# Sorted experts of layer 1: buffers for rows and weights, and the order of their loads

## The edit

There are eight row buffers in place of three and four weight buffers in place of three. The rows of six tiles are asked for ahead of the loop. In the loop the load of weights (three tiles ahead) stands in front of the load of rows (six tiles ahead). The computation is the same.

```diff
-        W = 3
+        W, R = 4, 8
         w = [sb(f"w{i}", [P, 3, DF]) for i in range(W)]
-        xr = [sb(f"xr{i}", [P, H, P + 1]) for i in range(3)]
+        xr = [sb(f"xr{i}", [P, H, P + 1]) for i in range(R)]
...
             def rows(j):
-                if j >= 3:
-                    sp.wait_ge(y_out[(j - 3) % 2], 16 * H * ((j - 3) // 2 + 1))
-                sp.dma_start(xr[j % 3][:, :, :], d["sorted"][j * TILE1:(j + 1) * TILE1, :].rearrange("(i p) c -> p i c", p=P))\
-                    .then_inc(xr_in[j % 3], 16)
+                if j >= R:
+                    sp.wait_ge(y_out[j % 2], 16 * H * ((j - R) // 2 + 1))
+                sp.dma_start(xr[j % R][:, :, :], d["sorted"][j * TILE1:(j + 1) * TILE1, :].rearrange("(i p) c -> p i c", p=P))\
+                    .then_inc(xr_in[j % R], 16)
 
             for j in range(W):
                 weights(j)
             sp.wait_ge(spread, 16 * TOPK2 * NT)
+            lead = R - 2
+            for j in range(lead):
+                rows(j)
             for j in range(TILES1):
-                rows(j)
-                if j >= W:
-                    weights(j)
+                if W <= j + W - 1 < TILES1:
+                    weights(j + W - 1)
+                if j + lead < TILES1:
+                    rows(j + lead)
```

More of the change, by code:

```diff
@@ L2306, in experts1 @@
         tail = [sb(f"tail{i}", [P, NB, P]) for i in range(2)]
-        w_in, xr_in = [sem(f"w_in{i}") for i in range(W)], [sem(f"xr_in{i}") for i in range(3)]
+        w_in, xr_in = [sem(f"w_in{i}") for i in range(W)], [sem(f"xr_in{i}") for i in range(R)]
         spread, y_out = sem("spread"), [sem(f"y_out{i}") for i in range(2)]
@@ L2326, in _ @@
                 for i in range(H):
-                    ids = xr[j % 3][:, i, P:P + 1].bitcast(mybir.dt.uint32)
+                    ids = xr[j % R][:, i, P:P + 1].bitcast(mybir.dt.uint32)
                     nc.gpsimd.indirect_dma_start(
@@ L2373, in turn @@
             def turn(j):
-                pe.wait_ge(xr_in[j % 3], 16 * (j // 3 + 1))
+                pe.wait_ge(xr_in[j % R], 16 * (j // R + 1))
                 after(pe, xT_ready, j - 1)
                 for i in range(H):
-                    last = nc.tensor.transpose(x_ps[j % 2][:, i * P:(i + 1) * P], xr[j % 3][:, i, 0:P], st["ident"][:, :])
+                    last = nc.tensor.transpose(x_ps[j % 2][:, i * P:(i + 1) * P], xr[j % R][:, i, 0:P], st["ident"][:, :])
                 last.then_inc(xT_done, 1)
```

## What the kernel has to compute

```python
def _L1_ffn_ref(x, gate_W, W_gate, W_up, W_down):
    B, T, D = x.shape                      # 8, 512, 128
    xf = x.reshape(B * T, D)
    logits = xf @ gate_W.T
    pi = _sinkhorn(-logits)
    _, top_idx = jax.lax.top_k(pi, TOP_K)  # TOP_K = 2
    g = jnp.einsum('nd,efd->enf', xf, W_gate)
    u = jnp.einsum('nd,efd->enf', xf, W_up)
    y = jnp.einsum('enf,edf->end', jax.nn.silu(g) * u, W_down)
    n_ar = jnp.arange(xf.shape[0])
    out = jnp.zeros_like(xf)
    for k in range(TOP_K):
        out = out + y[top_idx[:, k], n_ar] * pi[:, k:k + 1]
    return out.reshape(B, T, D)
...
    g = _silu(_L1_ffn_ref(xn, ...))
    x = x + s * g
```

## Where the time went without the edit

| what | value |
|---|---|
| time of the profiled execution, its span | 4226.62 us, 4224.9 us |
| mean granted TensorE clock over the span, as a share of full speed | 0.764 |
| end of the scatter of rows to `sorted`, first transpose of a tile | about 3595 us, 3596.7 us |
| last transposes of a tile, last down matmuls | 4141.7 us, 4150 us |
| loads of rows and of weights | 39 of 129 KB, 39 of 768 KB |
| 3600 to 3700 us: PE, DVE, ACT, POOL busy | 55.9, 14.6, 13.7, 11.5 us of 100 |

### One profiled run, no edit

How to read it: one execution, slowest core, us unless ns; L and a number is a source line. 1 busy time by engine, 2 the same in 40 slices (tenths; PEclk the granted TensorE clock), 3 DMA queues, 4 the chain that set the end, 5 groups by cost and what they waited for, 6 DMA issues and landing times. The chain is left out here.

```text
span 4224.9 us, 46524 instructions
## 1 busy us (share of the span) xinstructions
PE 2747.4 (65%) x16137; PEld 1745.2 (41%) x16137; DVE 1918.7 (45%) x3619; ACT 1367.1 (32%) x2816; POOL 724.5 (17%) x956
## 2 busy tenths in 40 slices
PE   2368879999999626999944559898344310555552
PEld 1134435555555323444433338788222210444441
DVE  3378766666666443333335558122555561111113
ACT  2246645555555422333343320000333220111111
POOL 1222115555555200000000000000100005111110
PEclk7679989999999858999955555667566555777776
DMA  1121100000000020000021123310000301222222
GB/s 57 53 54 36 42 26 3 4 4 4 4 4 1 19 66 19 13 14 5 0 63 39 48 73 101 84 45 15 4 0 0 90 0 61 66 70 70 70 70 83
DMA packets 186183, 156.25 MB, mean 37 GB/s; under 512 B 54426, under 2 KB 166797, under 8 KB 185565
## 3 DMA queue, kind: packets, MB, share of 16 engines
q1 hardware_dynamic: 177242, 142.53, 12.0%
q0 software_dynamic: 4544, 9.35, 0.7%
q10 hardware_dynamic: 4224, 2.10, 0.2%
HBM read 111.86 MB, written 47.22 MB: 38 GB/s over the span
## 5 line engine op out<-in xcount | busy, mean ns | idle before, releaser
L2447 DVE TENSOR_TENSOR f_act<-f_silu,f_gu 128x256 f32<-128x256 f32 x156 | 65.7, 421 | 568.6 <-ACT f_silu L2426 568.4
L1276 DVE TENSOR_TENSOR x_hg<-x_h,x_g_ps 128x512 f32<-128x512 f32 x248 | 170.7, 688 | 329.6 <-PE x_y_ps L1221 296.8
L938 ACT ACTIVATE a_p<-a_s_ps,a_nmax 128x512 f32<-128x512 f32 (+3 forms) x512 | 268.1, 542 | 129.1 <-DVE a_nmax L854 129.1
L854 DVE TENSOR_REDUCE a_nmax<-a_s_ps 128x2 f32<-128x1024 f32 (+3 forms) x256 | 205.1, 822 | 170.0 <-PE a_s_ps L755 166.5
L1261 ACT ACTIVATE x_h<-x_h_ps,x_w 128x512 f32<-128x512 f32 x256 | 175.8, 687 | 324.1 <-PE x_g_ps L1217 296.2
L1213 PE MATMUL x_h_ps<-x_anT,x_w 128*128 128x512 f32 x512 | 263.6, 598 | 25.3 <-DMA x_gT<-gT_d 24.7
L912 POOL TENSOR_SCALAR a_p<-a_p,a_rden 128x512 f32<-128x512 f32 (+3 forms) x512 | 263.9, 536 | 12.1 <-DVE a_rden L861 11.9
L2377 PE MATMUL f_x<-ident,f_xr 128*128 128x128 f32 x78 | 26.3, 443 | 350.5 <-DMA f_xr<-sorted_d 350.5
L1221 PE MATMUL x_y_ps<-x_hg,x_w 128*128 128x512 f32 x496 | 253.1, 592 | 0.0
L554 DVE TENSOR_REDUCE a_shift<-a_s_ps 128x2 f32<-128x1024 f32 (+3 forms) x256 | 202.1, 820 | 53.9 <-PE a_s_ps L461 51.8
L2426 ACT ACTIVATE f_silu<-f_gu 128x256 f32<-128x256 f32 x156 | 59.9, 384 | 487.7 <-PE f_gu L2389 485.2
(11 more groups left out here) (433 smaller groups left out, 5901.6 us busy)
## 6 DMA issues: line engine op xcount, KB each, us to landing
f_w<-in_wgud SPq DMA_DIRECT2D x39, 768.0 KB
l_band<-in_fir_long SPq DMA_DIRECT2D x16, 768.0 KB
parts_d<-p_parts SPq DMA_DIRECT2D x16, 384.0 KB, 2.5
a_qs<-parts_d SPq DMA_DIRECT2D x96, 64.0 KB
a_ks<-parts_d SPq DMA_DIRECT2D x96, 64.0 KB
sorted_d<-in_fill SPq DMA_DIRECT2D x1, 5031.0 KB
f_xr<-sorted_d SPq DMA_DIRECT2D x39, 129.0 KB
x_w<-in_w SPq DMA_DIRECT2D x8, 514.0 KB
```

The source lines that it names most:

```text
L854: last = nc.vector.tensor_reduce(nmax[g % 4][:, 2 * at:2 * at + 2], s_ps[g % 2][:, :, c:c + width(i)], AX.X, ALU.max, negate=True)
L938: last = nc.scalar.activation(p[g % 4][:, h, c:c + width(i)], s_ps[g % 2][:, h, c:c + width(i)], ACT.Exp, bias=nmax[g % 4][:, col], accum_ ...
L1276: nc.vector.tensor_tensor(hg[q][:, :], h[q][:, :], g_ps[q][:, :], ALU.mult).then_inc(hg_ready, 1)
```

## On the chip

Faster: a run takes 7.7% less time than it did.

| kernel | median, us | runs | ratio to before, 95% interval |
|---|---|---|---|
| before | 4222.68 | 4218.39 to 4224.21, 4 runs | |
| after | 3893.75 | 3892.36 to 3900.62, 4 runs | 0.9226 (0.9210 to 0.9242) |

The kernel is 329 us faster. The span of the profiled executions went from 4224.9 to 3891.5 us, 333.4 us less. Before this stage nothing moved: the first tile's transposes start at 3596.02 us instead of 3596.7. Behind it nothing moved either: the time from the first load of the final sum to the end is 59.6 us before (4165.26 to 4224.9) and 60.1 us after (3831.41 to 3891.5). So the whole gain lies in the loop over the 39 tiles. (The table of before has 4150 us for the last down matmuls; that is too early, the last down product ended at 4159.5 us.)

What follows compares the result with a forecast made beforehand. The prediction took TensorE to be bound by the rows' round trip; the loop falls from 554 to about 230 us, saving some 320 us, about 70 of them clock, giving 3906 us, 8 times in 10 between 3888 and 3945 us.

Steps and rivals of the forecast that it cites:

- The wait falls away: In the tile loop, eight buffers and a lead of six remove TensorE's wait for rows: 7.0 us times 36, about 251 us.
- The clock comes back: In the tile loop, idleness halves TensorE's clock at each tile's start (mean 0.72); full clock saves about 70 us.
- The new pace: In the tile loop, TensorE needs 5.9 us per tile at full clock, so the 39 tiles take about 230 us.
- The old length of the loop: Before the change, 554 us pass from the first transpose to the last down product.
- What comes next in line: Per tile, transfers of 1.04 MB take 2.6 us and GpSimd's two scatters about 2.5 us; neither reaches 5.9 us.
- The ways to slower or to half of the gain: Clock stays at half: 11.5 us per tile, near 4095 us; slow transfers, weights delaying rows: 16.3 us, about 4270 us.

## Afterwards

### Why the prediction was right, and where its sizes were off

**The main cause.** There were too few row buffers. The result of a tile is scattered by token numbers that lie in its row buffer, so the buffer is free only once the scatter has landed. With three buffers the rows of the next tile but one could only be asked for after the scatter of the tile just computed: from the end of a down product over VectorE's copy, two indirect DMAs and a row load back to TensorE took 8.2 us (3623.3 to 3631.5 us), and only one piece of 0.87 us was hidden in it. The end of that chain in the kernel before (start, length in us, what):

```profile
3625.21 0.34 DVE f_yr L2440
3625.55 0.27 issue
3625.82 0.96 POOL y_d L2328
3626.77 0.31 issue
3627.08 2.23 DMA y_d<-f_yr,f_xr
3629.30 0.02 issue
3629.32 2.16 DMA f_xr<-sorted_d
```

The landing of the second scatter and the row load are 4.4 of the 8.2 us. Another 1.9 us pass before the copy starts, as in VectorE's program the product of the next piece stands in front of it (it ends at 3625.2 us); no run moves the copy ahead of it. The cause is shown by two runs: eight row buffers alone, with all else as before, took 3896.07 us (whole change 3893.75, the kernel before 4225.31 beside it), and all the rest of the change with three row buffers took 4224.29 us.

**The wait falls away: right, a little small.** The prediction took 7.0 us of idleness for 36 tiles, 251 us. The stretch behind that number ends at 4140 us and holds 35 waits, 7.17 us each; the 36th ends at 4141.6 us. TensorE's waits for rows behind the first tile are 350.5 - 92.2 = 258.3 us before and none after. The prediction gave as the reason that a row load then waits for a scatter of two tiles ago; in the kernel after SyncE waited for scatters 1.0 us in all ahead of its row loads.

**The clock comes back: right.** The prediction put about 70 us down to it, as the first pieces after each gap ran at 1.2 GHz. In the kernel before, two matmul records of gate and up took 1.06 us behind a gap (at 3618.91 us) and 0.59 us later in the same tile (at 3623.74 us). The loop is 333.2 us shorter; without the 258.3 us of waiting 74.9 us remain, 2.1 us per tile. They are in the matmuls themselves. The loop before and the loop after (us, busy us and records of PE, its weight loads, DVE, ACT, POOL; granted clock, DMA share, GB/s):

```profile
3596.00:4160.00 564.00, 302.95 (x1326) 250.21 (x1326) 78.79 (x195) 71.68 (x196) 72.84 (x76) 0.73 0.21 68
```

```profile
3596.00:3826.00 230.00, 228.37 (x1326) 190.09 (x1326) 78.75 (x195) 71.56 (x196) 72.94 (x76) 0.99 0.50 163
```

The same 1326 matmul records kept TensorE busy for 74.6 us less, while the other engines' work stayed the same. Measured by itself, with the gap filled by needless matmuls and the waits left in place, the kernel took 4156.82 us, 68.5 us less than before, at a granted clock of 1.00 in place of 0.73; its loop alone was 65.1 us shorter. There a tile takes 13.2 us, 7.4 us more than the 5.8 us of the gapless loop, where the gap before was 7.2 us. That 0.2 us per tile is most of what is missing to 74.9 us (an estimate from these periods).

The Trainium skill has it in "TensorE: Matmul & The Clock Gate", Part 1: "the default state is throttled, and activity releases the throttle". In this loop the trace agrees, with 0.50 in the 96 us ahead of it, in which TensorE works 3.64 us, and 1.00 in it. Elsewhere in these kernels being busy was not enough: from 2535 to 2640 us, in an earlier stage that the change doesn't touch, TensorE shows busy for 100.55 of 105 us at a granted clock of 0.50, before and after, and no run here shows why. The section of the Trainium skill's same page on the oscillation of the clock describes a loop in which a wait for a DMA in every tile makes every next tile start cold; the trace agrees, with the 1.06 us behind a gap against 0.59 us.

**The new pace: right within 2%.** The prediction had 5.9 us per tile and the loop in about 230 us; measured are 5.80 us and 229.6 us (3596.0 to 3825.6). That the second number fits so well is partly luck: 39 tiles of 5.80 us are 226.2 us, and the other 3.4 us lie at the start and the end of the loop, for which the sum had no term.

**The old length of the loop: the step that was off.** The prediction said that 554 us pass from the first transpose to the last down product. Its end was taken from a stretch of the trace that stops at 4150 us, and the last two down products lie behind that. The last one:

```profile
4157.47 2.05 PE L2397 MATMUL f_y<-f_w,f_act 128*128 128x128 f32 x16 [0.93 <-DVE f_act L2447]
```

This row is of the timeline of the kernel before. The loop took 4159.5 - 3596.7 = 562.8 us, so the saving is 562.8 - 229.6 = 333.2 us and not some 320. Of the 12 us between the 3906 us forecast and the 3893.75 us measured this is 8.8 us; most of the rest is that 554 - 230 = 324 us was rounded to some 320.

**What comes next in line: right, with one term small.** The prediction gave 2.6 us of transfers per tile and 2.5 us of GpSimd, both under the 5.9 us of TensorE. GpSimd issues its scatters 1.27 us apart, 2.5 us per tile. The DMA engines are busy 0.56 of the time, 3.2 us per tile, and move 185 GB/s, about 330 GB/s of busy time: the mixture of weights, rows of 516 bytes and scatters of 512 bytes does not reach the 407 GB/s of the weights alone. Which part of it costs the most isn't shown. It is still far under 5.8 us.

**The ways to slower or to half of the gain.** The prediction had about 4095 us for a clock that stays at half and about 4270 us for transfers so slow that the weights hold the rows back. Both numbers come, to within 3 us, from 36 tiles of 15 us each and not from the 554 us of the forecast; worked out from the forecast they would be about 4124 and 4312 us, and the forecast worked out their way would be 3896 us. Neither case came: the clock didn't stay at half, and the transfers didn't stay at 73 GB/s: they moved 185 GB/s without a matmul waiting for them. That low figure was what the loop asked for, not what the queues can do. Placing the weights in front of the rows held nothing back: with three row buffers and this order the time was that of before.

**The depth isn't needed.** With four row buffers and nothing else the kernel took 3926.35 us, 299 us less than the kernel before measured beside it, where eight gave 329. The round trip of 8.1 us is longer than one tile of 5.8 us and a piece of 0.87 us. Two tiles would hide it by far (2 x 5.8 + 0.87 = 12.5 us), so by this estimate five buffers should suffice; no run has five.

### What to carry to other kernels

Find out how long a buffer is held, down to its last reader: here that was an indirect DMA out, which used the indices beside the rows, and not the matmul. Then compare the round trip from its release to its next use with the computation that is hidden in it. Each further buffer hides one more tile, until the round trip is covered; here going from four to eight still gave 30 us, and the order of the loads gave nothing. Where the gaps of TensorE are long enough to show a granted clock under 1.00, their removal is worth more than their length: here 258 us of waiting gave 333 us.

### What the runs showed of the hardware

- Needless work made a kernel faster. 7.07 us of matmuls into an unread bank in each of 36 gaps took 68.5 us off, since the work behind the gaps ran at 2.4 GHz instead of 1.2 (granted clock 1.00 instead of 0.73).
- The clock didn't fall in every gap. With four row buffers TensorE stood idle for 28.3 us in 22 gaps (1.09, 1.92 and 1.69 us in three of them) and the granted clock was 0.99 over 230 us; with three it stood idle 7.2 us in every tile and had 0.73.
- TensorE can be busy and still have half the clock: 100.55 us busy of 105 at a granted clock of 0.50, from 2535 to 2640 us, where the experts' loop had 1.00. The runs don't show why.
- A wait hides a part of the next. With four row buffers long and short tiles mostly took turns, and the loss was 32.6 us where 1.5 us in each tile would have made it 56.
- An indirect scatter of 128 rows of 512 bytes landed 2.21 to 2.23 us after its issue in the kernel before, on all 37 occasions on the chain that ended last (68 GB/s in that loop). With four row buffers (156 GB/s) the 17 on that chain took 2.21 to 3.56 us. The Trainium skill's page "DMA: Bandwidth & Descriptors", in its anatomy of one DMA by GpSimd's path, has about 2.0 us as the fixed cost of a DMA, most of it for the receipt of the write; the trace agrees in size, and no run here divides it.
